# New front order, two blocks kept on the core, numbers read in groups and gates applied to returned rows in a routed feed-forward kernel

## Chip, cores and metric

One core of one Trainium2 chip runs the whole program. The metric is device time in microseconds (us) of one execution, the median of several runs.

## What is computed

The input x is 4 sequences of 512 tokens of 128 numbers (2048 tokens). A mixing layer and then a mixture of experts are applied, each as x + layernorm(layer(layernorm(x))).

```python
# mixing layer, on the normalised x: circular convolution with a key, decay over time, correlation with a key
bound = irfft(rfft(x) * rfft(bind_key))
hologram = einsum('ts,bsd->btd', decay_matrix, bound)        # decay_matrix: d ** (t - s) for t >= s
x + gate * irfft(rfft(hologram) * conj(rfft(unbind_key)))
# experts, on the normalised x, tokens flattened: the 2 of 8 experts with the highest probability
probs = softmax(xt @ router_w)
top_p, top_i = top_k(probs, 2)
for e in range(8):
    gate_e = sum(where(top_i == e, top_p, 0))
    out = out + gate_e[:, None] * (gelu(xt @ w1[e]) @ w2[e])  # w1: 128 x 512, w2: 512 x 128
```

## The kernel before, in words

Tokens stand in 16 tiles of 128 (4 per sequence). The kernel has three stages, and every engine has its own hand-written list of instructions; semaphores order them. What follows names the helper of each engine as the code does.

**Front.** The two convolutions are one 128x128 matrix, `mixt`/`mix_ps`, made from two Hankel matrices of the keys (`hankel`, loaded by ACT's queue; `h0c` is one of them less its mean). For sequence `s`, PE transposes the tiles (`turn_tokens`, L641), ACT copies the result (`turned`, L521), PE multiplies by the mix and the router (`through_mix`, L650, into `u_ps`), ACT scales that by 1/std (`scaled`, L530, L533, into `nmx`), and PE applies the decay (`through_time`, L663 and L665, into `ret_ps`). DVE takes statistics (`spread`, L811, L815), adds the residual (`residual`, L823 to L829, into `x1`), picks two experts for each token (`choose`, up to L866), and finds with PE's help (`ranks`, L672 to L678) the row of each pick in its expert's region in DRAM (`find_slots`, into `slot_of`). `one_over_std` gives the next norms' 1/std by Newton steps (L875 to L907; the last, `shift3`, releases ACT). ACT norms the rows (`normed`, L550, L554, into `rows`). The softmax weights are the gates: DVE gives exponents (`exponents`), ACT the exponential (`exps`, L539), and DVE the two gates (`gates`, L957 to L966), which before are written into column `GATE` of each row. POOL then scatters the rows, 128 at a time, to DRAM (`dispatch`, L476, tensor `slots_dram`): 8 indirect DMAs for a sequence, after it has waited for slots, gates and rows.

**Blocks.** Each expert's region is cut into blocks of 128 rows; 39 blocks hold every case. Which block comes when is a table that DVE makes in three parts (`early_table` for blocks 0 to 8 and 9 to 16, `late_table` for 17 to 38): `block_row` says where a block lies and `block_expert` whose it is. SP waits until all rows that a part can name are there (`dispatched`), reads a block's row number into a register (L363) and loads the block (L364, `xg`). Between parts 2 and 3, SP writes 8 blocks of zero rows behind the last row of each expert (`pad`, L367, L368), and part 3 waits for their landing. For block `i`, PE transposes the rows (`turn_rows`, L717), multiplies by w1 (`up`, L734) and by w2 (`down`, L746); ACT copies the transposed rows (`rows_out`, L581) and applies gelu (L587). PE's order in iteration `i` is `turn_rows(i+2)`, `up(i+1)`, `down(i)`. The w1 of a block is copied to a fixed place, by ACT for blocks 0 to 8 (L573, L574) and by DVE after that (`fetch`, L1106, L1109). The result is multiplied by the gate of its row while it is moved out of PSUM, by ACT (L606) or, for blocks 9 to 29, by DVE (L1136). POOL scatters it to DRAM by token (L495, `returned_dram`).

**End.** SP loads the returned pairs of rows in six pieces (`PIECES`, L400, `yk`), each when the blocks that can hold its tokens have been sent. DVE adds the two rows of a token (`put_together`, L1144, or with gates for the last sequence L1149 and L1154), takes statistics (L1158, L1161), computes 1/std (for the first three pieces itself, `early_one_over_std`; for the others POOL does, L452 and L460), normalises (`finish`, L1197) and adds `x1` (L1201). ACT and SP store the output.

## Time and profile before

| | us |
|---|---|
| median of 3 runs | 157.63 |
| lowest and highest | 156.81 and 158.37 |
| the profiled execution | 156.23 |
| its span, first to last instruction | 154.4 |
| PE busy | 116.4 |
| DVE busy | 90.4 |
| POOL busy | 85.3 |
| ACT busy | 74.4 |
| chain that ended last, share of PE | 32% |
| the same, DVE, DMA, SP's queue, POOL | 18%, 15%, 10%, 8% |

The profiled execution took 1.83 us more than the span of its instructions. Busy shares are means over three stages which have different limits, so the rows are read by stage. PE runs matmuls, PEld their weight loads, a letter q behind an engine is its sequencer. A transfer's row says when it was issued or how long it was under way.

### The profile page before, as it was taken

What the parts mean: (1) busy time and instruction counts of PE and PEld (TensorE: products, weight loads), DVE (VectorE), ACT (ScalarE), POOL (GpSimd) and SP (SyncE); (2) the same over time, 40 slices, a digit from 0 to 9 for tenths busy, and PEclk for the clock granted to TensorE, in tenths of its full rate; (3) what the DMA queues carried; (4) which work ended last, traced back from release to release, by engine and by line L of the source; (5) the groups of instructions that cost most, each with busy time, mean ns of one, the idle gap of its engine ahead of it and who ended that gap; (6) DMA issues with size and microseconds to landing.
All of it is one profiled execution on the core that took longest, in us unless ns stands there. A gap on an engine that the chain in (4) does not pass through costs nothing.

```text
span 154.4 us, 3643 instructions
## 1 busy us (share of the span) xinstructions
PE 116.4 (75%) x925; PEld 114.1 (74%) x925; DVE 90.4 (59%) x445; ACT 74.4 (48%) x192; POOL 85.3 (55%) x118
## 2 busy tenths in 40 slices
PE   7378986498970399999999249999999999980000
PEld 7377985497970299999999249999999999970000
DVE  1469368967899486559444302344444459899930
ACT  3032272915777395688546203666666466653000
POOL 7435434577277437737777777765555555552410
PEclk9956999659997558999999955999999999997555
DMA  2999930011111424114443334343336415139220
GB/s 45 258 371 401 370 76 0 0 52 52 41 37 54 103 70 103 55 34 99 115 125 103 90 97 109 105 107 103 86 92 176 164 38 170 34 104 259 54 63 0
DMA packets 19027, 17.04 MB, mean 110 GB/s; under 512 B 2512, under 2 KB 15824, under 8 KB 19008
## 3 DMA queue, kind: packets, MB, share of 16 engines
q1 hardware_dynamic: 14720, 11.20, 25.4%
q0 software_dynamic: 2272, 4.69, 9.2%
q10 hardware_dynamic: 2016, 0.92, 2.3%
q8 instruction: 8, 0.13, 0.4%
q14 instruction: 11, 0.09, 0.2%
HBM read 10.07 MB, written 6.73 MB: 109 GB/s over the span
## 4 chain that ended last, share of the span: by engine, by line
PE 32%; DVE 18%; DMA 15%; issue 10%; SPq 10%; POOL 8%; ACT 2%; ACTq 1%; POOLq 0%; DVEq 0%
PE ret_ps L746 10%; POOL slots_dram L476 6%; PE u_ps L734 5%; PE ret_ps L734 5%; PE ret_ps L665 4%; DMA hankel<-keys_dram 4%; DMA slots_dram<-rows,slot_of 3%; SPq L363 3%; DVE yk L1197 3%; DMA xg<-slots_dram 3%; DMA yk<-returned_dram 3%; SPq L367 2%; SPq L364 2%; PE ret_ps L663 2%; SPq L368 2%
## 5 line engine op out<-in xcount | busy, mean ns | idle before, releaser
L495 POOL DMA_INDIRECT returned_dram<-y,xg x39 | 37.8, 968 | 23.8 <-DVE y L1136 11.1
L746 PE MATMUL ret_ps<-w,hid_t 128*128 x312 | 42.9, 283 | 0.0
L476 POOL DMA_INDIRECT slots_dram<-rows,slot_of x32 | 31.3, 978 | 18.7 <-issue 7.9
L746 PEld LDWEIGHTS ret_ps<-w,hid_t 128*128 128x128 f32 x312 | 39.7, 199 | 0.1
L734 PE MATMUL u_ps<-xg_t,w_now 128*128 128x128 f32 x160 | 22.9, 290 | 0.0
L734 PE MATMUL ret_ps<-xg_t,w_now 128*128 128x128 f32 x152 | 21.7, 290 | 0.0
L734 PEld LDWEIGHTS u_ps<-xg_t,w_now 128*128 128x128 f32 x160 | 21.2, 206 | 0.0
L1109 DVE COPY w_now<-w 128x512 f32 x30 | 13.1, 435 | 13.5 <-issue 12.3
L1136 DVE TENSOR_SCALAR y<-ret_ps,xg 128x128 f32<-128x128 f32 x21 | 7.4, 351 | 22.0 <-PE ret_ps L746 21.9
L734 PEld LDWEIGHTS ret_ps<-xg_t,w_now 128*128 128x128 f32 x152 | 20.2, 206 | 0.0
L587 ACT ACTIVATE hid_t<-u_ps 128x512 f32<-128x512 f32 x20 | 11.9, 596 | 10.5 <-PE u_ps L734 10.0
L587 ACT ACTIVATE hid_t<-ret_ps 128x512 f32<-128x512 f32 x19 | 11.3, 596 | 10.5 <-PE ret_ps L734 10.5
L665 PE MATMUL ret_ps<-nmx,decay_m 128*128 128x136 f32 x80 | 13.8, 310 | 0.0
L665 PEld LDWEIGHTS ret_ps<-nmx,decay_m 128*128 128x128 f32 x80 | 12.5, 221 | 0.0
L452 POOL TENSOR_SCALAR ve<-mv 128x4 f32<-128x4 f32 (+2 forms) x10 | 1.9, 194 | 18.5 <-DVE mv L815 12.9
L663 PE MATMUL ret_ps<-nmx,delta 128*128 128x136 f32 x32 | 7.9, 334 | 5.1 <-DVE x L825 3.3
L530 ACT ACTIVATE nmx<-u_ps,rstd 128x144 f32<-128x144 f32 x16 | 5.7, 377 | 11.7 <-issue 5.2
L663 PEld LDWEIGHTS ret_ps<-nmx,delta 128*128 128x128 f32 x32 | 5.8, 224 | 5.8 <-DVE x L825 3.4
L717 PE MATMUL xt_ps<-delta,xg 128*128 128x128 f32 x20 | 5.9, 297 | 5.3 <-DMA xg<-slots_dram 5.3
L717 PE MATMUL u_ps<-delta,xg 128*128 128x128 f32 x19 | 5.6, 296 | 5.4 <-DMA xg<-slots_dram 5.4
L460 POOL TENSOR_TENSOR rstd<-ve,minus_half 128x4 f32<-128x4 f32 (+2 forms) x10 | 9.0, 899 | 0.8
L606 ACT ACTIVATE y<-ret_ps,xg 128x128 f32<-128x128 f32 x18 | 6.6, 367 | 5.4 <-PE ret_ps L746 5.4
(168 smaller groups left out, 184.0 us busy)
## 6 DMA issues: line engine op xcount, KB each, us to landing
xg<-slots_dram SPq DMA_DIRECT2D x39, 65.0 KB, 1.9
w<-w_dram SPq DMA_DIRECT2D x1, 2048.0 KB, 11.1
yk<-returned_dram SPq DMA_DIRECT2D x3, 512.0 KB, 4.3
x<-x_dram SPq DMA_DIRECT2D x4, 256.0 KB, 6.0
out_dram<-x ACTq DMA_DIRECT2D x3, 256.0 KB, 3.0
returned_dram<-y,xg POOLq DMA_INDIRECT x39, 3.0
slots_dram<-pads SPq DMA_DIRECT2D x8, 65.0 KB
slots_dram<-rows,slot_of POOLq DMA_INDIRECT x32, 2.3
```

Of the source, the lines that this page charges most:

```text
L460: pool.tensor_tensor(out=rstd[n][:, first:end], in0=ve[n][:, first:end], in1=minus_half[:, 0:end - first], op=ALU.pow).then_inc(rstd_done[ ...
L476: pool.indirect_dma_start(out=slots, out_offset=bass.IndirectOffsetOnAxis(ap=slot_of[:, t, k:k + 1], axis=0), in_=rows[:, t, k, :], in_off ...
L495: pool.indirect_dma_start(out=returned, out_offset=bass.IndirectOffsetOnAxis(ap=xg[i][:, ADDR:ADDR + 1].bitcast(I32), axis=0), in_=y[i][:] ...
L587: act.activation(hid_t[i % 2][:].rearrange("p c t -> p (c t)"), up_ps[i % 2], ACT.Gelu_apprx_tanh).then_inc(gelu_done, 1)
L606: act.activation(y[i][:], y_ps[i % 2][:, 0:D], ACT.Copy, scale=xg[i][:, GATE:GATE + 1]) \
L663: pe.matmul(ret_of(s, c), ident, nmx[s % 2][:, c, WD:], start=True, stop=False)
L665: mm = pe.matmul(ret_of(s, c), decay_m[:, P * (c - b):P * (c - b + 1)], nmx[s % 2][:, b, 0:WD], start=False, stop=b == c)
L717: pe.transpose(xgt_ps[i % 2][:, 0:P], xg[i][:, 0:D], ident).then_inc(xgt_mm, 1)
L734: mm = pe.matmul(up_ps[i % 2][:, P * c:P * (c + 1)], w1_now[i % W1_DEEP][:, P * c:P * (c + 1)], xg_t[i % 2][:], start=True, stop=True)
L746: mm = pe.matmul(y_ps[i % 2][:, 0:D], hid_t[i % 2][:, c, :], w2[:, bass.ds(e, 1), c, :].rearrange("p a f -> p (a f)"), start=c == 0, stop= ...
L1109: dve.tensor_copy(w1_now[i % W1_DEEP][:], w1[:, bass.ds(e, 1), :].rearrange("p a f -> p (a f)")) \
L1136: dve.tensor_scalar(y[i][:], y_ps[i % 2][:, 0:D], xg[i][:, GATE:GATE + 1], None, ALU.mult) \
```

## The change

The edits, by engine and place:

1. **Front of PE and ACT.** The transposes of sequence 0 come ahead of the matmuls on the keys, and ACT's copy of them ahead of its two copies of the mix. PE does `through_mix(2)` and `turn_tokens(3)` ahead of `through_time(1)`, and `through_mix(3)` ahead of `through_time(2)`. ACT scales sequence 2 and copies sequence 3 before it norms the rows of sequence 0. There are 14 warm-up products for 11 at the start, and 12 new ones behind `ranks(2)`. The router is loaded by POOL's queue instead of ACT's.
2. **Gates.** A row in DRAM has 129 numbers for 130; POOL no longer waits for gates. ACT does the three early exponentials behind `normed(2, 0)`, ahead of `rows_out(0)`; DVE computes the early gates behind `late_table` and applies them to the returned pairs (`put_together`, one multiply more for each piece). The results of blocks leave PSUM by plain copies.
3. **DVE's front.** `find_slots(0)` comes ahead of `exponents(0)`, the tables run without gates between their steps, and the row numbers of the pads are made ahead of the first w1 fetches.
4. **Numbers in groups.** SP, ACT and DVE read up to 8 (ACT 9) numbers by one load, and SP reads them before it waits for the rows. DVE fetches w1 up to two at a time and further ahead.
5. **ACT norms sequence 3** in iterations 4 and 5 for 5 and 6.
6. **Two blocks are not sent.** Blocks 37 and 38 stay in SBUF: PE adds their rows for the last tile with two one-hot matrices each (`sel`, made by DVE from the addresses). SP first clears the last tile's place in `returned_dram`. The last two pieces become one.

```diff
-PIECES = ((0, 4), (4, 8), (8, 12), (12, 14), (14, 15), (15, 16))
+PIECES = ((0, 4), (4, 8), (8, 12), (12, 14), (14, 16))
+LAST_TILE = TILES - 1
+SENT = blocks_before(LAST_TILE)
+KEPT = tuple(range(SENT, BLOCKS))
-WARMING = 11
+WARMING = 14
 WARMING_AGAIN = 20
+WARMING_LAST = 12
+GROUP = 8
-NORMED_AT = ((2, 1, 0), (3, 0, 5), (3, 1, 6))
+NORMED_AT = ((2, 1, 0), (3, 0, 4), (3, 1, 5))
...
+        def experts_of(engine, blocks):
+            _, values = nc.values_load_multi_w_load_instructions(
+                block_expert[0:1, blocks.start:blocks.stop], engines=[engine], min_val=0, max_val=E - 1)
+            return dict(zip(blocks, values))
...
+            sp.dma_start(returned[K * P * LAST_TILE:K * TOKENS, :].rearrange("(p k) d -> p k d", k=K),
+                         pads[:, 0:K, 0:D]).then_inc(cleared, 16)
...
             sp.wait_ge(table_done[1], 2)
+            found = rows_at(block_row, range(READY_STEPS[1], READY_STEPS[2]))
             wait_dispatched(2)
-            for i in range(READY_STEPS[1], READY_STEPS[2]):
-                load_block(i)
+            load_blocks(found)
             sp.wait_ge(pad_rows_done, 1)
-            for e in range(E):
-                pad(e)
+            for e, first in rows_at(pad_row, range(E)):
+                sp.dma_start(slots[bass.ds(first, P), :], pads[:, e, :]).then_inc(padded, 16)
             sp.wait_ge(table_done[2], 2)
+            found = rows_at(block_row, range(READY_STEPS[2], READY_STEPS[2] + GROUP))
             sp.wait_ge(spare_padded, 16)
             sp.wait_ge(padded, 16 * E)
             wait_dispatched(3)
-            for i in range(READY_STEPS[2], BLOCKS):
-                load_block(i)
+            load_blocks(found)
+            for first in range(READY_STEPS[2] + GROUP, BLOCKS, GROUP):
+                load_blocks(rows_at(block_row, range(first, min(first + GROUP, BLOCKS))))
...
                 pool.wait_ge(slots_done, s + 1)
-                if s < GATED_SEQS:
-                    pool.wait_ge(gates_done, K * (s + 1))
...
             turned(0)
+            act.wait_ge(mix_mm, 1)
+            act.activation(mixt[:], mixt_ps, ACT.Copy, scale=scalars[:, 0:1]).then_inc(mix_out, 1)
...
             turned(2)
-            exps(0)
+            scaled(2)
+            turned(3)
             normed(0, 0)
             normed(0, 1)
-            scaled(2)
-            turned(3)
             scaled(3)
             normed(1, 0)
-            exps(1)
             normed(1, 1)
...
+            normed(2, 0)
+            for s in range(EARLY_SEQS):
+                exps(s)
             rows_out(0)
-            normed(2, 0)
-            exps(2)
             rows_out(1)
...
             through_mix(1)
             turn_tokens(2)
-            through_time(1)
             through_mix(2)
             turn_tokens(3)
+            through_time(1)
             pe.wait_ge(consts, 3)
             ranks(0)
+            through_mix(3)
             through_time(2)
-            through_mix(3)
...
+            pe.wait_ge(sel_done, len(KEPT))
+            for n, i in enumerate(KEPT):
+                wait_y(pe, i)
+                for k in range(K):
+                    mm = pe.matmul(sel_ps[k], sel[n][:, k, :], y[i][:], start=n == 0, stop=n == len(KEPT) - 1)
...
+            fetched = W1_BY_ACT + W1_AHEAD
             for i in EVICT_DVE:
-                if i + W1_AHEAD < BLOCKS:
-                    fetch(i + W1_AHEAD)
+                for k in range(fetched, min(fetched + 2, i + W1_DEEP, BLOCKS)):
+                    fetch(k)
+                    fetched = k + 1
                 dve.wait_ge(down_mm, i + 1)
-                dve.tensor_scalar(y[i][:], y_ps[i % 2][:, 0:D], xg[i][:, GATE:GATE + 1], None, ALU.mult) \
-                    .then_inc(y_by_dve, 1)
+                dve.tensor_copy(y[i][:], y_ps[i % 2][:, 0:D]).then_inc(y_by_dve, 1)
...
+                        dve.tensor_tensor(out=pair, in0=pair, op=ALU.mult,
+                                          in1=gate[:, part:last, :].unsqueeze(3).broadcast_to([P, last - part, K, D])) \
+                            .then_inc(yk_gated, last - part)
...
+            def last_together():
+
+                dve.wait_ge(sel_mm, 1)
+                dve.wait_ge(last_sent, 1)
+                dve.scalar_tensor_tensor(out=yk[:, LAST_TILE, D:2 * D], in0=sel_ps[0],
+                                         scalar=gate[:, LAST_TILE, 0:1], in1=ff[:, LAST_TILE, :],
+                                         op0=ALU.mult, op1=ALU.add).then_inc(last_sent, 1)
```

In PE's list, between the transposes of sequence 2 and the ranking of sequence 0, this stood before (L641 turns tokens, `u_ps` is the mix, L663 and L665 are the decay):

```order
L641 MATMUL xt_ps<-delta,x 128x128 [waits xt_out,x_loaded2]
L641 MATMUL xt_ps<-delta,x 128x128 x3
L663 MATMUL ret_ps<-nmx,delta 128x136 [waits rx_done,nm_done]
L665 MATMUL ret_ps<-nmx,decay_m 128x136
...
L650 MATMUL u_ps<-wide,xt 128x144 [waits xw_out,nm_done,xt_out]
L650 MATMUL u_ps<-wide,xt 128x144 x3
L641 MATMUL xt_ps<-delta,x 128x128 [waits xt_out,x_loaded3]
L641 MATMUL xt_ps<-delta,x 128x128 x3
```

and now (the same helpers are L654, L663, L676 and L678 here):

```order
L654 MATMUL xt_ps<-delta,x 128x128 [waits xt_out,x_loaded2]
L654 MATMUL xt_ps<-delta,x 128x128 x3
L663 MATMUL u_ps<-wide,xt 128x144 [waits xw_out,nm_done,xt_out]
L663 MATMUL u_ps<-wide,xt 128x144 x3
L654 MATMUL xt_ps<-delta,x 128x128 [waits xt_out,x_loaded3]
L654 MATMUL xt_ps<-delta,x 128x128 x3
L676 MATMUL ret_ps<-nmx,delta 128x136 [waits rx_done,nm_done]
L678 MATMUL ret_ps<-nmx,decay_m 128x136
```

The mix of sequence 2 has moved ahead of the decay of sequence 1, which stands behind it in PE's order.

In SP's list, the first of the loads of blocks 9 to 16 stood so before (`ISA` are register operations):

```order
L363 TENSOR_LOAD block_row [waits dispatched2,table_done1]
L363 ISA x2
L364 ISA
L364 DMA xg<-slots_dram 128x130
L363 TENSOR_LOAD block_row
```

and so now:

```order
L366 TENSOR_LOAD block_row [waits table_done1]
L366 ISA x16
L395 ISA [waits dispatched2]
L395 DMA xg<-slots_dram 128x129
L395 ISA
```

One load and its sixteen register operations now stand ahead of the wait for the rows, and each transfer has one register operation left.

DVE's list, for the last tile, was before:

```order
L1149 TENSOR_SCALAR yk<-yk,einv 128x128 [waits yk_loaded5]
L1154 SCALAR_TENSOR_TENSOR yk<-yk,gate 128x128 [waits yk_gated]
L1158 BN_STATS st<-yk 128x6 [waits ff_done]
L1161 BN_AGGR mv<-st 128x2 [waits stats_done3]
L1197 TENSOR_SCALAR yk<-yk,mv,rstd 128x128 [waits rstd_done3]
L1201 TENSOR_TENSOR x<-yk,x 128x128 [waits x1_fixed,ff_normed]
```

and is now, from the pair of the last tile on:

```order
L1198 TENSOR_TENSOR yk<-yk,gate 128x256
L1202 TENSOR_TENSOR yk<-yk 128x128 [waits yk_gated]
L1212 SCALAR_TENSOR_TENSOR yk<-ret_ps,gate,yk 128x128 [waits last_sent,sel_mm]
L1216 SCALAR_TENSOR_TENSOR yk<-rank_ps,gate,yk 128x128 [waits last_sent]
L1186 BN_STATS st<-yk 128x6 [waits ff_done]
L1189 BN_AGGR mv<-st 128x2 [waits stats_done3]
L1254 TENSOR_SCALAR yk<-yk,mv,rstd 128x128 [waits rstd_done3]
```

Four products and sums stand where two stood, and the norms of tiles 12 to 14 now come behind the last tile's statistics.

## Rows read from the trace of the kernel before

**Rows 1.** The page: busy tenths of PE, and its granted clock, in 40 slices.
```profile
PE   7378986498970399999999249999999999980000
PEclk9956999659997558999999955999999999997555
```
**Rows 2.** Timeline of PE at three of its pauses (start, length, [idle before]).
```profile
8.28 0.77 PE L629 MATMUL ret_ps<-h0c,hankel 128*128 128x128 f32 x2 [2.98 <-DVE h0c L803]
...
29.31 0.79 PE L663 MATMUL ret_ps<-nmx,delta 128*128 128x136 f32 x2 [3.31 <-DVE x L825]
...
90.93 0.47 PE L717 MATMUL u_ps<-delta,xg 128*128 128x128 f32 x1 [4.89 <-DMA xg<-slots_dram]
```
**Rows 3.** Windows of 0.5 us: span, busy of five engines, clock, DMA.
```profile
7.50:8.00 0.50, 0.00 (x0) 0.00 (x0) 0.43 (x3) 0.00 (x0) 0.00 (x0) 0.61 1.03 210
...
28.00:28.50 0.50, 0.00 (x0) 0.00 (x0) 0.47 (x4) 0.47 (x2) 0.50 (x1) 0.59 0.00 0
```
**Rows 4.** Timeline of the front, PE, ACT and DVE.
```profile
12.30 2.13 PE L650 MATMUL u_ps<-wide,xt 128*128 128x144 f32 x8
...
23.80 1.14 PE L650 MATMUL u_ps<-wide,xt 128*128 128x144 f32 x8
...
28.78 0.18 DVE L823 TENSOR_TENSOR lr<-ret_ps,rstd 128x32 f32<-128x32 f32 x1
...
39.18 0.16 DVE L907 SCALAR_TENSOR_TENSOR shift<-mv,root 128x4 f32<-128x4 f32 x1
...
43.23 5.88 ACT L574 ACTIVATE w_now<-w 128x512 f32 x9 [1.18 <-DVE block_expert L1022]
...
54.55 1.28 ACT L594 ACT_TABLE_LOAD   x1
...
55.95 0.58 ACT L587 ACTIVATE hid_t<-u_ps 128x512 f32<-128x512 f32 x1
```
**Rows 5.** Timeline of POOL: the first scatters of sequences 1 and 2.
```profile
42.50 0.96 POOL L476 DMA_INDIRECT slots_dram<-rows,slot_of  x1 [2.61 <-DVE rows L966]
...
56.14 0.96 POOL L476 DMA_INDIRECT slots_dram<-rows,slot_of  x1 [3.79 <-DVE rows L966]
```
**Rows 6.** The chain that ended last, around block 17: start, length, what.
```profile
65.00 2.38 DMA slots_dram<-rows,slot_of
...
67.44 0.26 SPq L363
...
85.36 2.85 DMA slots_dram<-pads
```
**Rows 7.** Timeline of PE: `down` of blocks 14, 16 and 36.
```profile
84.98 1.06 PE L746 MATMUL ret_ps<-w,hid_t 128*128 x8
...
96.45 1.06 PE L746 MATMUL ret_ps<-w,hid_t 128*128 x8
...
134.37 1.06 PE L746 MATMUL ret_ps<-w,hid_t 128*128 x8
```
**Rows 8.** Timeline of DVE in the end.
```profile
131.19 0.69 DVE L1144 TENSOR_TENSOR yk<-yk 128x512 f32<-128x512 f32 x1
...
141.60 0.48 DVE L1149 TENSOR_SCALAR yk<-yk,einv 128x128 f32<-128x128 f32 x2
...
148.69 0.29 DVE L1201 TENSOR_TENSOR x<-yk,x 128x128 f32<-128x128 f32 x1
```
**Rows 9.** Lines of DVE by form: mean ns, idle before them.
```profile
L1109 DVE COPY w_now<-w 128x512 f32 x30 | 13.1, 435 | 13.5 <-issue 12.3 <-PE u_ps L734 1.2
...
L1065 DVE TENSOR_TENSOR seg_past<-seg_end,step_no 128x880 f32<-128x880 f32 x1 | 1.1, 1065 | 0.0
...
L1201 DVE TENSOR_TENSOR x<-yk,x 128x256 f32<-128x256 f32 x1 | 0.4, 426 | 0.0
```
**Rows 10.** SP's instructions of L363: count, then ns min/median/max.
```profile
L363 SPq TENSOR_LOAD <-block_row x39: 262/270/465, 49.0 to 112.5; - x39
L363 SPq FUSED_REGOPS  x39: 152/152/189, 49.5 to 112.8; - x39
```

More of the change, by code:

```diff
@@ L119, in build @@
         step_no = sb("step_no", [P, MOST])
+        last_addr = sb("last_addr", [P, K, P])
+        sel = [sb(f"sel{i}", [P, K, P]) for i in range(len(KEPT))]
         pads = sb("pads", [P, E + SPARE, ROW])
@@ L400, in _ @@
                 sp.dma_start(yk[:, first:end, :], back[:, first:end, :]).then_inc(yk_loaded[i], 16)
-            for i, (first, end) in list(enumerate(PIECES))[EARLY_PIECES:]:
+            for i, (first, end) in list(enumerate(STORED))[EARLY_PIECES:]:
                 sp.wait_ge(out_done, i + 1)
@@ L491, in _ @@
                             dispatch(CHUNKS * s + c, k)
-            for i in range(BLOCKS):
+            pool.wait_ge(cleared, 16)
+            for i in range(SENT):
                 wait_y(pool, i)
@@ L498, in _ @@
                     in_=y[i][:], in_offset=None).then_inc(y_sent[[i < b for b in BACK].index(True)], 16)
-            for first, end in PIECES[EARLY_PIECES:]:
+            for first, end in ROOTED:
                 one_over_std(3, first, end)
@@ L571, in _ @@
             act.wait_ge(w1_loaded, 16)
-            for i in range(W1_BY_ACT):
-                e = act.value_load(block_expert[0:1, i:i + 1], min_val=0, max_val=E - 1)
+            for i, e in experts_of(mybir.EngineType.Activation, range(W1_BY_ACT)).items():
                 act.activation(w1_now[i][:], w1[:, bass.ds(e, 1), :].rearrange("p a f -> p (a f)"), ACT.Copy) \
@@ L1098, in _ @@
             run(choose(0, chosen_from))
+            less_top(0)
+            run(spread(1, 1))
+            run(find_slots(0))
             run(exponents(0))
-            run(spread(1, 1))
-            run(gates(0))
-            run(find_slots(0))
+            expert = {}
             def fetch(i):
-                e = dve.value_load(block_expert[0:1, i:i + 1], min_val=0, max_val=E - 1)
+                if i not in expert:
+                    end = min(i + GROUP, FIRSTS[2] if i < FIRSTS[2] else BLOCKS)
+                    expert.clear()
+                    expert.update(experts_of(mybir.EngineType.DVE, range(i, end)))
+                e = expert[i]
                 if i >= W1_DEEP:
@@ L1189, in finish @@
             def finish(i):
-                first, end = PIECES[i]
+                first, end = STORED[i]
                 if i < EARLY_PIECES:
@@ L1202, in finish @@
                                   op=ALU.add).then_inc(out_done, 1)
-            for i in range(EVICT_DVE[-1] + W1_AHEAD + 1, BLOCKS):
-                fetch(i)
+            dve.wait_ge(gates_done, EARLY_SEQS)
             for i in range(EARLY_PIECES):
```

146 lines of the change are left out of this document (81 added, 65 removed).

## The prediction

> **What bounds the kernel now.** I read the page by stage first. PE's busy tenths fall to 2 or 1 in the first fifth, near slice 13 and near slice 23; from slice 15 on they are 9, and in the last four 0 [rows 1]. So the front is a chain over engines, the block loop is bound by PE, and the end has no PE in it. The timeline of PE gives the loop's pace: `down` of blocks 16 and 36 start 37.92 us apart, 1.896 us a block. Blocks 14 and 16 start 11.47 us apart where two blocks take 3.79: one hole costs 7.68 us [rows 7]. The chain of waits says why: the rows of sequence 2 have landed at 67.4; then SP loads 8 blocks and writes 8 pads, each behind its own number, from 67.44 to 85.36, 1.1 us apiece; the last pad lands at 88.2 [rows 6], and PE has block 17 at 90.93 [rows 2]. PE had waited 4.89 us, and its clock was then at half for some 5 us [rows 1, 2]. Third, the wait rows: POOL waited for gates ahead of sequences 1 and 2, 2.61 and 3.79 us [rows 5]. Last, DVE's end: from the landing of the third piece at 131.19 to 148.98 it hardly stops [rows 8]. All sums are against the profiled execution, 156.23 us (span 154.4 and 1.83 around it), which is 1.40 below the median of 157.63.
>
> **A, the start of the block loop, 2.6 us earlier.** I follow the new order. If the clock stays high: the mix of sequence 0 ended at 14.43, after transposes, copies and the key matmuls one behind the other [rows 4]. Now the transposes are done while PE would wait for the keys (it waited 2.98 us [rows 2]), and the keys' transfers start 0.4 earlier, since the router has left ACT's queue. From 7.9: key products 0.7, two handovers to ACT and DVE 1.2, four transposes 0.3, mix 1.14 (its row at full clock): 11.2. The decay of sequence 0 follows in 3.9, at 15.05. The order then costs something: the mix of sequence 2, ahead of the decay of sequence 1, needs ACT's copy, and ACT first scales sequence 1. Mix 1.14, ACT 2.45 and 0.61, mix 1.14, transposes 0.6, decay 3.6: 24.5, and DVE starts on sequence 1 at 26.85 for 28.78. From there DVE is the chain. Before, PE started the decay of sequence 2 at 29.31, at half clock, and DVE waited for it; now it is done by then, so DVE's `shift3` of sequence 1 comes at 35.5 for 39.3. ACT norms (2.7), and reads nine numbers ahead of its first w1 copy. One number is 0.27 and 0.15 [rows 10] and some 0.10 between; nine are 2.9 where one took 0.9. Copies of 5.88, norms 1.3, three exponentials 0.65 (moved ahead of `rows_out(0)`), two copies 0.6, the table 1.28 and gelu: the first gelu starts at 51.5 for 55.95 [rows 4], 4.4 earlier.
> The other end is the clock. In this order PE pauses 2.7 us while ACT scales sequence 1. In the trace the pauses of 2.98 and 3.31 us both lost the clock [rows 2]: it fell at 7.6 and 28.1, 2.3 and 2.1 us after their start [rows 3]. If it falls here, mix, transposes and decay take 8.1 for 5.3, decay 1 ends at 27.5, DVE is 1 us later than before and regains 1.7 at the decay of sequence 2, and the first gelu comes only 1.4 us earlier. If it is low only up to the first mix (small matmuls with pauses of about 1 us), 2.6. The pause is nearest to one that lost the clock, but the gain of the key part has its own row, so I take 2.6 and keep 1.4 and 4.4.
> The Trainium skill (TensorE: Matmul & The Clock Gate, Part 4: PE-mode transpose) says that transposes don't count as PE work for the clock. The trace has no stretch of transposes alone to show it; by that rule the moved transposes do not hold the clock and A lies between 1.4 and 2.6.
>
> **B, the hole, 7.7 us gone.** Two things move block 17. POOL starts sequence 1 when it is through with sequence 0, and sequence 2 when ACT has normed it ahead of the block loop, so the rows of sequence 2 land at 60.3 to 63 for 67.4. SP then needs 0.55 for each transfer (of the 1.1, 0.27 and 0.15 [rows 10] and some 0.13 go) and 2.4 for a group: 8 loads 4.4, numbers of the pads 2.4, 8 pads 4.4, landing 2.85 [rows 6]. That is 14.1 for 20.9, so 77.1 at the latest. Sequence 3's rows are the other condition: ranked behind block 2, normed from 61.6 to 64, scattered 8 by 1.265 (0.96 and the 0.30 between), landed by 77. Block 17 is there at 79 and PE wants it at 84: 5 us of cover. Without it each us late is a us lost, and beyond 2 the clock too. What is late next is ACT, below. The pads' numbers stand ahead of DVE's fetches and are in time.
> The Trainium skill (DMA: Bandwidth & Descriptors, Latency and other measured facts) gives `tensor_load` a floor of about 0.6 us; the rows show 0.27 on SP, so the trace doesn't agree. By the rule 7 loads of 8 saved give 4.2 us a group, by the rows 2.2; block 17 has cover by both and the sum stays.
>
> **C, ACT's norms of sequence 3, 0.75 us lost.** They stand one iteration earlier than before, but DVE's 1/std comes 2.4 us after PE's `ranks(3)`, which is bound to block 3. ACT reaches them about 0.5 us too early, and gelus 5 and 6 queue behind the wait and 1.3 us of norms each. Before, the same norms cost 0.3 us of PE. Bounds 0.3 and 1.2.
>
> **D, DVE's groups in the loop, 0.5 us lost.** A fetch is a copy of 0.43, and before it stood idle 0.41 on average for its single number [rows 9]. A pair of fetches without those costs some 1.0 and an eviction 0.35; with a group's 2.5 us between them the results of blocks 11 and 15 come about 0.4 and 0.5 us later than PE's `down` of 13 and 17 want them. If the sequencer reads ahead, none of it shows: 0 to 1.0. Plain copies for scaled ones, and the early gates (three times 0.6 us behind the table): hidden, since up to there DVE is more than 1 us ahead of `up(12)`.
>
> **E, the end, 1.8 us longer.** The third piece still comes at the same distance from block 30 and starts DVE's last chain. Its gates are a product of 128x1024: by 1065 ns for 880 [rows 9] 1.25 us. Pieces 0 and 1 pay the same, and two `sel` of 0.43, but between the last eviction and that landing, 8.6 us for 7.3. From 141.60 to 148.98 DVE took 7.38 us [rows 8]. Now, with 0.69 and 0.43 for 512 and 256 numbers [rows 8, 9]: tiles 12 and 13 1.97, tile 14 1.35, the last tile's pair 0.78, the two sums from PSUM 0.81, its statistics 0.53, three finishes 2.5: 7.94, 0.56 more. The two unsent blocks bring the last rows several us earlier (results at 138.65, PE's four products 1 us), but DVE isn't there: at 146. So they gain nothing in this order. Bounds 0.9 (half of the new multiplies hidden) and 2.5. The clearing transfer and the sends behind it lie beside the front.
>
> Sum: -2.6 - 7.7 + 0.75 + 0.5 + 1.8 = -7.25. 156.23 becomes 149.0, and the median 157.63 becomes 150.4.
>
> **Rivals.** (1) The clock falls in PE's new pause. For it: both near rows. Against: it fell only 2.1 us or more after a start, which leaves little of 2.7. A is 1.4: 151.6. (2) The clock stays high through the front and DVE's groups are hidden: 4.4 + 7.7 - 0.75 - 1.8 = 9.55 less, 148.1. For it: the pauses around the keys are short. (3) The hole stays, because another of block 17's conditions is as late as the pads: -2.6 + 0.75 + 0.5 + 1.8 = +0.45, 158.1. Against: no condition is later than 79. (4) The other side: DVE is late with every result. Two fetches and an eviction with single-number gaps would be 2.03 us, above PE's 1.896; the groups come on top, and PE's many short waits leave it at half clock, where a block costs some 1.6 more (of the hole's 7.68, 4.89 was the pause and the other 2.8 fell on less than two blocks [rows 2, 7]). From 5 such blocks all gain is lost; with the 9 blocks in which DVE fetches pairs it is 14.4, which gives 164.8. Against it: DVE may be two blocks late with a result before PE waits.
>
> **How the numbers follow.** Forecast 0.38, (1) 0.30, (2) 0.20, (3) 0.04, (4) 0.04, other 0.04. The range takes the ends of A to E: -10.9 gives 146.7 and -4.4 gives 153.2; with the runs' own spread of about 0.8, 146.0 to 154.0. About 1% is what a measurement of this kernel tells from no change. Faster 0.91: forecast, (1), (2) and a part of the rest; same 0.04: mostly (3); slower 0.05: (4) and a part of the rest.
>
> **What would show it.** Right: no PE pause over 1 us between blocks 2 and 38; blocks at 1.9 us; POOL never waiting for gates; the first load of block 17 near 77; the last DVE instruction about 12 us behind the last `down` (10.8 before), and `sel` products long done when DVE sums them. A is read from the first gelu: 53.3, with 51.5 and 54.6 for (2) and (1), and the clock in PE's pause near 17 to 20 us. Wrong: a hole near block 17, an eviction that `down` waits for in more than two blocks, or an end under 10.8 us, which would mean that the unsent blocks pay.

## The result, and the profile after

The changed kernel takes 146.81 us (median of 4 runs, 146.37 to 147.74) where the kernel before, on the same chip, takes 157.22 (155.16 to 158.37): a ratio of 0.942, 95% interval 0.930 to 0.954. The forecast was 150.4. The profiled execution took 147.24 us (span 145.5, granted clock 0.917 over the span); in the frame of the prediction's sum, which began at 156.23 and came to 149.0, that is 8.99 us less instead of 7.25.

The page's rows of the changed kernel, PE's busy tenths and the granted clock:

```profile
PE   6979399939967599999998998999999999950000
...
PEclk9999969995999869999999999999999999996555
```
Against [rows 1] the 0 at slice 13 and the 2 near slice 23 are gone: no stretch of the block loop is without PE any more. The clock still falls in the front, at slices 6, 10 and 14 to 15, each time for one or two slices where it was two to four.

I measure the 8.99 at four marks, each a row in both traces: the start of `down` of block 1 (59.81 before), of `down` of block 36 (134.37, [rows 7]), DVE's last end (148.98, [rows 8]) and the end of the execution. The timeline of PE after, `down` of blocks 1, 10, 18 and 36:

```profile
54.37 1.06 PE L767 MATMUL ret_ps<-w,hid_t 128*128 x8
...
71.98 1.06 PE L767 MATMUL ret_ps<-w,hid_t 128*128 x8
...
89.98 1.06 PE L767 MATMUL ret_ps<-w,hid_t 128*128 x8
...
124.39 1.06 PE L767 MATMUL ret_ps<-w,hid_t 128*128 x8
```
The block loop starts 5.44 us earlier. From block 1 to 36 it took 74.56 us and takes 70.02: 4.54 less. Pace would make it 66.36 (35 blocks of 1.896), so 3.66 us of pauses are left, and 2.83 of them stand between blocks 10 and 18 (18.00 for 15.17). The rest is 0.23 at block 3 (as before), 0.30 at blocks 6 and 7 (before, 0.29 one block later) and 0.27 at block 25, behind DVE's fourth group of reads. From `down` of block 36 to DVE's last end it was 14.61 and is 16.28: 1.67 more. Behind that, 0.68 less. Sum: -5.44 - 4.54 + 1.67 - 0.68 = -8.99. The forecast, on the same marks, was -2.6, -6.45, +1.8 and 0. So two terms were missed, in opposite directions: the start by 2.8 and the loop by 1.9. That the total came out near is in part luck.

**The front.** Timeline of PE after, from its warm-up to the mix of sequence 2:

```profile
4.70 1.84 PE L644 MATMUL ret_ps<-warm_src 128*128 128x128 f32 x12
6.62 0.63 PE L654 MATMUL xt_ps<-delta,x 128*128 128x128 f32 x4
7.22 0.46 PE L700 MATMUL ret_ps<-h0c,hankel 128*128 128x128 f32 x2
...
9.00 1.20 PE L663 MATMUL u_ps<-wide,xt 128*128 128x144 f32 x8
...
18.32 1.61 PE L663 MATMUL u_ps<-wide,xt 128*128 128x144 f32 x8 [2.64 <-ACT xt L541]
```
The pause of 2.98 us ahead of the keys [rows 2] is gone: the longer warm-up and the transposes lie in it, and the keys come at 7.22 for 8.28. The mix of sequence 0 ends at 10.20 for 14.43. Then comes the pause that the prediction spoke of, 2.64 us, and the clock does fall. Windows after (span, busy of five engines, clock, DMA):

```profile
18.50:19.00 0.50, 0.50 (x5) 0.50 (x6) 0.50 (x5) 0.00 (x0) 0.00 (x0) 1.00 1.06 291
19.00:19.50 0.50, 0.50 (x5) 0.50 (x4) 0.47 (x4) 0.00 (x0) 0.00 (x0) 0.55 1.02 280
22.00:22.50 0.50, 0.50 (x4) 0.50 (x4) 0.07 (x1) 0.50 (x4) 0.00 (x0) 0.54 0.62 106
22.50:23.00 0.50, 0.50 (x6) 0.50 (x6) 0.13 (x1) 0.50 (x2) 0.00 (x0) 1.00 0.36 57
```
It fell 0.7 us after PE had begun again and stayed at the lower of its two levels, 1.2 GHz, for 3.4 us. What leads to the first gelu is in these rows of DVE and ACT after:

```profile
27.27 0.19 DVE L850 TENSOR_TENSOR lr<-ret_ps,rstd 128x32 f32<-128x32 f32 x1
...
35.45 0.16 DVE L934 SCALAR_TENSOR_TENSOR shift<-mv,root 128x4 f32<-128x4 f32 x1
...
46.67 0.16 DVE L934 SCALAR_TENSOR_TENSOR shift<-mv,root 128x4 f32<-128x4 f32 x1
```
```profile
41.59 4.79 ACT L595 ACTIVATE w_now<-w 128x512 f32 x9 [3.32 <-issue]
46.86 0.88 ACT L570 ACTIVATE rows<-x,shift,root 128x128 f32<-128x128 f32 x2 [0.49 <-DVE shift L934]
47.77 0.42 ACT L574 ACTIVATE rows<-rows 128x256 f32<-128x256 f32 x1
...
48.89 1.28 ACT L616 ACT_TABLE_LOAD   x1
50.19 0.20 ACT L616 ACTIVATE warm<-scalars 128x1 f32<-128x1 f32 x1
50.30 0.58 ACT L608 ACTIVATE hid_t<-u_ps 128x512 f32<-128x512 f32 x1
```
DVE's `shift` of sequence 1 comes at 35.45 for 39.18 [rows 4] and that of sequence 2 at 46.67 for 50.41; ACT stands ready for the latter (it waits 0.49 us), and the gelu follows 3.63 us behind it, where before it was 5.54 behind. There ACT had first waited for block 0's rows, in this row of before:

```profile
52.76 0.28 ACT L581 ACTIVATE xg_t<-xt_ps 128x128 f32<-128x128 f32 x1 [3.65 <-PE xt_ps L717]
```

**DVE's numbers.** The chain that ended last runs over PE in the loop, with two pieces of DVE. The first, after:

```profile
59.87 0.16 DVE shift L934
60.11 1.91 issue
62.02 0.22 DVEq L361
62.35 0.19 DVEq L361
...
64.00 0.18 DVEq L361
64.35 0.40 issue
...
65.10 0.76 DVE w_now L1142 x2
...
72.85 0.54 DVE w_now L1142
73.43 1.16 PE u_ps L755 x8
```
DVE reads eight numbers (L361), 4.64 us without a copy, ahead of its first three fetches; behind them stands the late table, and block 12's weights are late for `up`. The second group comes at 77.9 and the third at 86.7, and each time PE waits for a result that is queued behind it:

```profile
79.00 1.15 PE L767 MATMUL ret_ps<-w,hid_t 128*128 x8 [0.55 <-DVE y L1174]
...
87.57 1.15 PE L767 MATMUL ret_ps<-w,hid_t 128*128 x8 [0.48 <-DVE y L1174]
```
These are `down` of blocks 13 and 17, which wait for the results of blocks 11 and 15. Over the pace of 1.896, blocks 11 and 12 lose 0.61 us, 13 and 14 lose 1.05, 17 and 18 lose 1.15.

**The end.** Timeline of DVE after:

```profile
121.44 1.22 DVE L1198 TENSOR_TENSOR yk<-yk,gate 128x1024 f32<-128x1024 f32 x1 [1.73 <-DMA yk<-returned_dram]
...
133.31 0.69 DVE L1198 TENSOR_TENSOR yk<-yk,gate 128x512 f32<-128x512 f32 x1
...
137.27 0.35 DVE L1212 SCALAR_TENSOR_TENSOR yk<-ret_ps,gate,yk 128x128 f32<-128x128 f32 x1
137.66 0.35 DVE L1216 SCALAR_TENSOR_TENSOR yk<-rank_ps,gate,yk 128x128 f32<-128x128 f32 x1
...
140.38 0.29 DVE L1258 TENSOR_TENSOR x<-yk,x 128x128 f32<-128x128 f32 x1
```
From the landing of the third piece to the last end it is 19.23 us, where [rows 8] give 17.79. It splits at the last gates' first product (133.31; 141.60 before): 11.87 us up to it for 10.41, and 7.36 behind it for 7.38. PE's products with `sel` are done by 129.35, and DVE takes them up at 137.27.

### The profile page after: what moved, and what is told of

The parts are those of the page before. It is cut to its first block, busy times and chain, and to the rows that moved or that the text cites. A ratio compares the mean times of both kernels' runs of the same rounds, so it can differ in the third digit from the quotient of the medians.

```text
span 145.5 us, 3649 instructions
## 1 busy us (share of the span) xinstructions
PE 117.2 (81%) x963; PEld 113.9 (78%) x963; DVE 92.0 (63%) x447; ACT 71.9 (49%) x192; POOL 86.8 (60%) x117
## 4 chain that ended last, share of the span: by engine, by line
PE 34%; DVE 33%; issue 8%; DMA 5%; DVEq 3%; ACT 3%; POOL 0%; POOLq 0%
PE ret_ps L767 14%; PE ret_ps L755 7%; PE u_ps L755 7%; DVE yk L1254 3%; DMA yk<-returned_dram 3%; DVEq L361 3%; DVE st L838 3%; PE ret_ps L678 2%; DMA returned_dram<-y,xg 2%; DVE yk L1198 2%; DVE st L1186 1%; DVE mv L842 1%; DVE x L852 1%; DVE yk L1202 1%; PE xt_ps L738 1%
## 5 line engine op out<-in xcount | busy, mean ns | idle before, releaser
L767 PE MATMUL ret_ps<-w,hid_t 128*128 x312 | 42.1, 279 | 1.0 <-DVE y L1174 1.0
L767 PEld LDWEIGHTS ret_ps<-w,hid_t 128*128 128x128 f32 x312 | 38.7, 195 | 1.5 <-issue 1.4
L755 PE MATMUL u_ps<-xg_t,w_now 128*128 128x128 f32 x160 | 21.5, 277 | 1.9 <-ACT xg_t L602 1.6
L1142 DVE COPY w_now<-w 128x512 f32 x30 | 12.8, 447 | 14.4 <-issue 11.0
L755 PEld LDWEIGHTS u_ps<-xg_t,w_now 128*128 128x128 f32 x160 | 19.5, 192 | 2.3 <-issue 1.7
L755 PEld LDWEIGHTS ret_ps<-xg_t,w_now 128*128 128x128 f32 x152 | 19.3, 199 | 0.0
L608 ACT ACTIVATE hid_t<-u_ps 128x512 f32<-128x512 f32 x20 | 11.9, 596 | 11.5 <-PE u_ps L755 11.5
L1174 DVE COPY y<-ret_ps 128x128 f32<-128x128 f32 x21 | 6.0, 286 | 14.4 <-PE ret_ps L767 14.3
L678 PE MATMUL ret_ps<-nmx,decay_m 128*128 128x136 f32 x80 | 13.7, 309 | 0.0
L678 PEld LDWEIGHTS ret_ps<-nmx,decay_m 128*128 128x128 f32 x80 | 12.4, 220 | 0.0
L570 ACT ACTIVATE rows<-x,shift,root 128x128 f32<-128x128 f32 x12 | 5.3, 489 | 7.6 <-DVE shift L934 7.4
L676 PE MATMUL ret_ps<-nmx,delta 128*128 128x136 f32 x32 | 7.5, 322 | 0.6 <-ACT nmx L550 0.6
L628 ACT ACTIVATE y<-ret_ps 128x128 f32<-128x128 f32 x18 | 5.0, 277 | 5.7 <-PE ret_ps L767 5.7
L602 ACT ACTIVATE xg_t<-xt_ps 128x128 f32<-128x128 f32 x20 | 5.5, 274 | 4.2 <-PE xt_ps L738 3.6
L644 PE MATMUL xt_ps<-warm_src 128*128 128x128 f32 x64 | 7.6, 276 | 0.0
```

Of the source, the lines that this page charges most:

```text
L608: act.activation(hid_t[i % 2][:].rearrange("p c t -> p (c t)"), up_ps[i % 2], ACT.Gelu_apprx_tanh).then_inc(gelu_done, 1)
L644: pe.matmul(where, warm_src[:], warm_src[:], start=True, stop=True)
L676: pe.matmul(ret_of(s, c), ident, nmx[s % 2][:, c, WD:], start=True, stop=False)
L678: mm = pe.matmul(ret_of(s, c), decay_m[:, P * (c - b):P * (c - b + 1)], nmx[s % 2][:, b, 0:WD], start=False, stop=b == c)
L755: mm = pe.matmul(up_ps[i % 2][:, P * c:P * (c + 1)], w1_now[i % W1_DEEP][:, P * c:P * (c + 1)], xg_t[i % 2][:], start=True, stop=True)
L767: mm = pe.matmul(y_ps[i % 2][:, 0:D], hid_t[i % 2][:, c, :], w2[:, bass.ds(e, 1), c, :].rearrange("p a f -> p (a f)"), start=c == 0, stop= ...
```

## The experiments

Each was timed in 5 rounds beside the kernel before on its own chip (medians there 155.7 to 156.9), so the ratios to the kernel before are what is compared: the changed kernel's is 0.942, and 0.01 is 1.6 us. Where a profile is used, the mark in it is named. A profile shows one execution, and the front differs between executions (see run 7).

**1. DVE reads its numbers singly.**
```diff
-                    end = min(i + GROUP, FIRSTS[2] if i < FIRSTS[2] else BLOCKS)
+                    end = i + 1
```


> The changed kernel, but DVE reads the number of each fetch by itself, just ahead of it, as in the kernel before. Theory 1 (from the trace of the changed kernel: `down` of blocks 10 and 18 start 18.0 us apart where eight blocks take 15.2, and DVE's two groups of reads stand in that stretch): the groups cost 2.8 us of the path, single reads give back 2 to 3 us, so about 144.3 where the changed kernel has 146.8. Theory 2 (the prediction's term D): 0.5 us, so 146.3. Theory 3: pairs of fetches with single reads are longer than a block, DVE falls behind and the kernel is slower than 147.5.

Measured: 143.98 us (142.48 to 144.41), ratio 0.919 (0.913 to 0.925). Theory 1 holds. In its profile `down` of blocks 10 and 18 start 72.26 and 87.43, 15.17 us apart, which is PE's pace to the last digit, and DVE never makes PE wait. The fetches by form, of this run and then of the changed kernel:

```profile
L1142 DVE COPY w_now<-w 128x512 f32 x30 | 12.8, 427 | 13.4 <-issue 11.9 <-PE u_ps L755 1.5
```
```profile
L1142 DVE COPY w_now<-w 128x512 f32 x30 | 12.8, 447 | 14.4 <-issue 11.0 <-PE u_ps L755 3.4
```
The figure behind "issue" is not the whole. The 11.0 us stand in three pieces (4.64, 2.62 and 3.74); the fourth group's is in the 3.4 that the row puts down to PE:

```profile
100.42 0.43 DVE L1142 COPY w_now<-w 128x512 f32 x1 [3.36 <-PE u_ps L755]
```
The product that this fetch waits for, `up` of block 21, ended at 93.94, long before DVE fell idle at 97.06, and the group's load starts at 96.8: it is reading too. So DVE stands idle ahead of its fetches for 14.4 us in four pieces, and for 13.4 (11.9 and 1.5) in thirty of 0.4 to 0.5: by this measure grouping saved DVE nothing. What hurt is that the four stand in one piece each, in front of results that PE wants. In this execution the front was slower than in that of the changed kernel (first gelu at 51.60), so the loop gave back more than the medians' difference of 2.8: from `down` of block 1 to that of block 36 it took 66.98 us for 70.02.

**2. ACT reads its nine numbers singly.**
```diff
-            for i, e in experts_of(mybir.EngineType.Activation, range(W1_BY_ACT)).items():
+            for i in range(W1_BY_ACT):
+                e = experts_of(mybir.EngineType.Activation, range(i, i + 1))[i]
```


> The changed kernel, but ACT reads the number of each of its nine w1 copies by itself. Theory 1: the group of nine (3.3 us without a copy) is on the path to the first gelu, its copies of 4.79 us become 5.9 with the reads between them, and some 1.3 us are given back: 145.5. Theory 2: the first gelu waits for something else (the rows of sequence 0, the table) and the time stays at 146.8.

Measured: 147.25 us (145.80 to 147.41), ratio 0.938 (0.932 to 0.945). Theory 2: the first gelu starts at 50.28 for 50.30. The group of reads is not on the path, and the row says what is:

```profile
39.29 5.77 ACT L596 ACTIVATE w_now<-w 128x512 f32 x9 [1.00 <-DVE block_expert L1052]
46.84 0.88 ACT L570 ACTIVATE rows<-x,shift,root 128x128 f32<-128x128 f32 x2 [1.78 <-DVE shift L935]
```
ACT is done with its copies 1.3 us earlier and waits that much longer for DVE's `shift` of sequence 2. In the changed kernel that wait is 0.49 us: so much slack the group of reads has, and no more.

**3. SP reads its numbers singly.** `rows_at` becomes a generator that reads one number just ahead of each transfer:
```diff
-            _, values = nc.values_load_multi_w_load_instructions(
-                table[0:1, part.start:part.stop], engines=[mybir.EngineType.SP], min_val=0, max_val=E * REGION - P)
-            return zip(part, values)
+            for j in part:
+                yield j, nc.sync.value_load(table[0:1, j:j + 1], min_val=0, max_val=E * REGION - P)
```


> The changed kernel, but SP reads each number just ahead of its transfer, as before. Theory 1: the early scatter of sequence 2 has already filled the hole, SP's 16 transfers at 1.1 us from 60.1 end near 78, the pads land near 81, block 17 near 83.5, when PE wants it: no more than 0.5 us lost, 147.0 to 147.5. Theory 2: it is the grouping that fills the hole; without it PE has a pause over 2 us at block 17 and the time is 149 or more.

Measured: 147.20 us (145.82 to 147.83), ratio 0.941 (0.934 to 0.947). The time is theory 1's, but PE does wait for block 17:

```profile
82.05 0.33 PE L737 MATMUL u_ps<-delta,xg 128*128 128x128 f32 x1 [1.16 <-DMA xg<-slots_dram]
```
`down` of blocks 14 and 15 are 3.28 us apart, 1.38 over the pace; and the wait for DVE's result at block 17, 1.15 over the pace in the changed kernel, is not there, since DVE caught up meanwhile. The two share their time.

**4. Only SP's groups, in the kernel before** (`rows_at`, `load_blocks` and the order of SP's program taken over, nothing else). It ran twice; the first profile is of its slowest execution.

> The kernel before with one part of the change: SP reads its numbers in groups of 8 and ahead of its waits. Theory 1: the grouping alone brings the pads' landing from 88.2 to about 81.5 and block 17 to about 84, the hole of 7.7 us goes: 149.5 for 157.2. Theory 2: the rows of sequence 2 still land at 67.4, so a part of the hole stays: 152 to 154. Theory 3: nothing moves, because another transfer is as late: 157.

> The same kernel as in run before_sp_groups (the kernel before with SP's numbers in groups), for a profile of a more usual execution: its profiled one took 151.6 us, the median was 147.4. Theory 1: the front is 2 us shorter in the usual execution (the clock in PE's pause near 29 to 32), the first gelu starts near 56 and block 17 is loaded before PE wants it: 147 to 148, and the hole with its half clock cost 7.7 us and more. Theory 2: the median of 147.4 was a matter of that chip and comes out near 149.5.

Measured: 147.44 us (145.56 to 151.63), ratio 0.938 (0.930 to 0.945); again 148.62 us (145.69 to 151.79), ratio 0.954 (0.943 to 0.965). The median over the 13 executions is 147.7. Theory 1 of the first holds in kind (the hole goes by this alone), and the gain, 9 us by the medians, is above the 7.7 that I gave it. For the second neither theory's number came: 148.62 lies between the two, and the first gelu of its profile is at 53.5 and not near 56. The profiles show where the spread comes from: the front decides it. Mix of sequence 0 and first gelu of the execution of 151.63, then of that of 145.69:

```profile
13.20 2.13 PE L654 MATMUL u_ps<-wide,xt 128*128 128x144 f32 x8
...
58.16 0.58 ACT L591 ACTIVATE hid_t<-u_ps 128x512 f32<-128x512 f32 x1
```
```profile
11.11 2.13 PE L654 MATMUL u_ps<-wide,xt 128*128 128x144 f32 x8
...
53.54 0.58 ACT L591 ACTIVATE hid_t<-u_ps 128x512 f32<-128x512 f32 x1
```
The first gelus are 4.62 us apart, of the 5.94 between the times; most of the rest is a pause of 1.08 us for block 17, in the slower one only. Of the 4.62, 2.09 lie ahead of the mix and 2.30 between it and the mix of sequence 1 (8.33 us for 6.03), since there the decay of sequence 0 ran at half pace in the slower one (0.66 us a row for 0.40). The clock's record shows 1.00 in that stretch, so here the products' lengths tell it and not the record. With the first gelu where [rows 4] have it, at 55.95, it would be 148.1 by the one and 149.4 by the other, 7 to 8 us under 156.23. So the hole was worth what the prediction said, within the spread, and the front of the kernel before moves by several us from one execution to the next.

**5. The keys first, as before.** `pe.wait_ge(keys_loaded, 32)` to the product with `cmat` again stand ahead of `turn_tokens(0)`, and ACT's two copies of the keys' products ahead of `turned(0)`; the longer warm-up and the router's new queue stay.

> The changed kernel, but PE multiplies the keys and the router ahead of the transposes of sequence 0, and ACT copies the keys' products ahead of those transposes, as in the kernel before. Theory 1: the transposes behind the keys delay the mix of sequence 0 by some 2 us, and all of it reaches the first gelu: 148.8 where the changed kernel has 146.8. Theory 2: from sequence 1 on DVE's own chain sets the front, so the delay is swallowed: 147.0 or less.

Measured: 147.36 us (146.17 to 148.24), ratio 0.947 (0.940 to 0.953). Nearer to theory 2, whose bound it misses by 0.36; against the changed kernel no difference can be told (the intervals overlap). The mix of sequence 0 starts at 9.76 for 9.00, yet the first gelu at 49.93 for 50.30, since this execution also kept its clock in the later pause (the mix of sequence 2 took 1.25 for 1.61 us). So the order of the keys is worth 0.76 us at its place and nothing that shows at the end. The mix came 2.5 us earlier than in [rows 4] with the order of before: in the rest of the new front, with the warm-up of 28 matmuls for 22 (ending at 7.28 in this run, 5.29 before) and the keys' transfers without the router ahead of them, the clock is at 1.00 where [rows 3] had 0.61 and then 0.50. These two were not taken apart.

**6. The decay of sequence 1 first, as before.**
```diff
-            through_mix(2)
-            turn_tokens(3)
             through_time(1)
+            through_mix(2)
+            turn_tokens(3)
```


> The changed kernel, but PE does the decay of sequence 1 ahead of the mix of sequence 2, as in the kernel before. Theory 1: PE needs not wait 2.64 us for ACT's copy of sequence 2, the decay of sequence 1 ends near 22 for 24.9, DVE starts on sequence 1 some 2 us earlier, and the first gelu comes 1 to 2 us earlier: 145 to 145.8. Theory 2: the mix and decay of sequence 2 come later by the same, DVE waits there and the time is 147 to 148.

Measured: 143.99 us (143.78 to 144.58), ratio 0.924 (0.919 to 0.930). Theory 1, and more, though the interval only just ends where that of the changed kernel begins. PE fills the pause with the decay, the clock stays at 1.00 up to 24 us, DVE comes to sequence 1 at 24.66 for 27.27, and the first gelu is at 47.91 for 50.30.

```profile
19.57 1.14 PE L663 MATMUL u_ps<-wide,xt 128*128 128x144 f32 x8
...
23.78 1.25 PE L663 MATMUL u_ps<-wide,xt 128*128 128x144 f32 x8 [1.35 <-ACT xt L541]
```
These are the mixes of sequences 2 and 3. Theory 2 feared for them, but the one is 1.25 us later and the other 1.17 earlier than in the changed kernel, and DVE takes up sequence 2 only at 35.70.

**7. The pause filled.**
```diff
             turn_tokens(2)
+            warm_up(12, rank_bank[:, 0, 0:P])
             through_mix(2)
```


> The changed kernel with 12 more products of the warm-up's kind between the transposes and the mix of sequence 2, so that PE is busy in the pause of 2.64 us before that mix (their result is never read). Theory 1: the clock falls there because PE pauses, the fall costs the decay of sequence 1 and with it DVE 1 to 2 us; now it stays high, DVE's `lr` of sequence 1 starts near 26 for 27.3 and the time is 145 to 145.8. Theory 2: the fall costs nothing of the end, or PE's filling is as long as the pause and delays the mix: 146.8 or more.

Measured: 145.84 us (144.60 to 146.93), ratio 0.938 (0.930 to 0.946). The profile has theory 1's mechanism: the mix starts at 18.31 for 18.32, the clock of 19.0 to 22.5 is 1.00, DVE's `lr` of sequence 1 starts at 25.59 for 27.27, the first gelu at 48.58 for 50.30. The fall cost the changed kernel's execution 1.7 us. The intervals of the medians overlap, so of the time alone I can only say that it is not slower.

That the filling is what kept the clock, this one profile can't show. The unfilled pause of 2.64 us stands in seven profiles, and in two of them, of runs 3 and 5, the clock stays at 1.00 through it and the decay behind it. The mix of sequence 2 in run 1 and in run 3:

```profile
18.31 2.29 PE L663 MATMUL u_ps<-wide,xt 128*128 128x144 f32 x8 [2.64 <-ACT xt L541]
```
```profile
18.57 1.25 PE L662 MATMUL u_ps<-wide,xt 128*128 128x144 f32 x8 [2.64 <-ACT xt L540]
```
From the start of this mix to DVE's `lr` of sequence 1 it is 7.3 us where the clock stays (runs 3, 5 and 7), 8.95 where it falls behind the mix's start (runs 2, 8, 9 and the changed kernel), and 10.3 in run 1, where it had fallen at 17.7, still in the pause. So the fall costs 1.7 us in the one case and 3.0 in the other.

**8. All blocks sent** (`SENT = BLOCKS`, pieces (12, 14), (14, 15), (15, 16), the last put together behind `finish(4)` as before; no `sel`, no clearing transfer).

> The changed kernel, but all 39 blocks are sent and read back, the last two pieces apart, as in the kernel before; nothing is multiplied by `sel`. Theory 1 (the prediction's term E: DVE's chain sets the end, the last rows are there before it wants them): no change, 146.4 to 147.2. Theory 2: the unsent blocks shorten the end, without them the last piece is waited for and the time is 148.5 or more.

Measured: 147.43 us (146.43 to 148.47), ratio 0.947 (0.940 to 0.954). From `down` of block 36 to DVE's last end it is 16.26 us (123.40 to 139.66) where the changed kernel has 16.28: theory 1's mechanism, with a median 0.2 above its bound and an interval that overlaps the changed kernel's. The end behind it is 0.7 us longer. The unsent blocks gain that at most.

**9. No gates on the first three pieces.**
```diff
+                        if i >= EARLY_PIECES:
...
                             pair = yk[:, part:last, :].rearrange("p t (k d) -> p t k d", k=K)
```


> The changed kernel without the multiplication of the first three pieces by their gates (these rows of the output lack the gates). Theory 1 (term E): the products of pieces 0 and 1 lie in DVE's idle time and only that of the third piece, 1.25 us, is on the path: 145.5. Theory 2: DVE catches up while it waits for the exponentials of sequence 3 or the last landing: 146.8. Theory 3: all three are on the path, 3.7 us: 143.1.

Measured: 145.95 us (144.80 to 146.17), ratio 0.935 (0.929 to 0.941). From the third piece's landing to DVE's last end 17.89 us (121.10 to 138.99) for 19.23: 1.34, theory 1's single product. The intervals of the medians overlap, so this rests on the trace.

**10. Both losses undone** (the edits of 1 and 6 together).

> The changed kernel with two of its parts undone: DVE reads the number of each fetch by itself, and PE does the decay of sequence 1 ahead of the mix of sequence 2. Theory 1: the two losses stand in different places (blocks 10 to 18, and the front) and add up: 2.8 and 2.8 us below the 146.8 of the changed kernel, 141.2. Theory 2: the earlier front meets another bound (the scatter of POOL, block 17), and half of one gain is lost: 142.5 or more.

Measured: 140.57 us (140.41 to 141.68), ratio 0.907 (0.900 to 0.913): the two add up. `down` of blocks 8 and 36 start at 64.59 and 117.68, 28 blocks of 1.896: PE waits for nothing there.

**11. ACT takes a part of the end** (on top of 10; DVE makes one row of shifts, ACT normalizes 8 tiles, DVE adds piece 1 behind `put_together(3)` and piece 2 behind the last tile's statistics).
```diff
+            for t in range(4, EARLY_TILES):
+                act.activation(ffn[:, t, :], ff[:, t, :], ACT.Identity, bias=end_shift[:, t:t + 1],
+                               scale=rstd[3][:, t:t + 1]).then_inc(ff_by_act, 1)
```


> The kernel of run single_time1 (140.6 us) with the end changed: ACT, which is idle there, normalizes the tiles of the second and third piece (8 of 12), DVE works out one row of shifts for it, adds the residual of these pieces later and starts on the gates of sequence 3 earlier. Theory 1 (term E, the end is DVE's own chain): DVE does its tail (7.35 us from the gates' first product) from 124.1 for 126.6 and two additions of 0.6 in between: 1.25 us less, 139.3. Theory 2: DVE then waits for the landing of the last rows or for ACT, and the time stays above 140.2.

Measured: 139.78 us (139.01 to 140.36), ratio 0.900 (0.894 to 0.905). From `down` of block 36 to DVE's last end 15.04 us (118.42 to 133.46) for 16.27 (117.68 to 133.95) in run 10: the 1.2 are there. The medians differ by 0.8 and the intervals overlap, since `down` of block 36 came 0.74 us later in this execution than in that of run 10; the last stores took no longer (4.6 us from DVE's last end to the span's, for 4.9). So the mechanism is shown by the trace and the gain only as a likely one. DVE now reaches the gates before ACT's exponential is there:

```profile
124.06 3.17 ACT L640 ACTIVATE yk<-yk,end_shift,rstd 128x128 f32<-128x128 f32 x8
124.18 0.19 DVE L995 TENSOR_REDUCE esum<-ex 128x4 f32<-128x32 f32 x1 [0.86 <-ACT ex L562]
```

## Why the prediction was right or wrong

**The total.** 150.4 was 3.6 above the median, inside the range, and faster was the likeliest side. It came that near partly by luck, since two misses cancel. Of the 3.6, 1.74 is the profiled sum's miss, which hides two larger ones of opposite sign; the other 1.8 lies between profile and median (the profiled execution of before was 1.40 under the median that I projected to, that of after 0.43 over its own).

**A, the start: -5.44 for -2.6, the largest miss.** It wasn't the choice between the two ends that failed, for both lay short. With a high clock I had the first gelu 4.4 us earlier, and in run 7 it is 7.4 earlier (48.58 for 55.95); with a fall I had 1.4, and it is 5.65. The rival of a clock that falls came true in its condition: the clock fell around PE's new pause in five of seven profiles. Its price of 2.8 us holds for run 1 (3.0), but in the changed kernel's own profile the fall cost 1.7. What the sum had wrong is this.

First, the longer warm-up: `WARMING` 11 to 14 stands in the diff and not in the sum. With it PE is busy until the keys are there, the clock stays high, and the mix of sequence 0 ends at 10.20 where I had 11.2. Run 5 shows that the order adds only 0.76 of the 3.3 by which the mix starts earlier; warm-up and queues make the rest, and they were not taken apart. Second, ACT's copies. I put nine reads ahead of them and still kept the row of 5.88 us [rows 4], which has the single reads between the copies. Behind the group they take 4.79 (run 2, single again: 5.77). So I had ACT done with them near 47.7 (51.5 less the 3.83 us behind them) and made it the chain to the first gelu; it is done at 46.38, and the chain is DVE's up to `shift` of sequence 2, at 46.67. Third, DVE's row. I had the `shift` of sequence 1 at 35.5 by a high clock, and it came at 35.45 by a clock that fell: that match is luck, for with the high clock of run 7 it is 33.77. The key part explains about 1.0 of these 1.7 us; for the other 0.7 no cause was tried.

Behind the `shift` of sequence 2, ACT is quicker by 1.9 us than before (3.63 for 5.54). There it had waited 3.65 us for PE to have turned block 0's rows, and did the norms of sequence 2 behind that. The sum had this stretch, at 3.83. SP loads block 0 at 44.4 for 49; that POOL no longer waits for gates is the likely reason and was not tried.

**B, the hole: gone, and worth 7.7.** Run 4 shows that the grouped reads alone do it, and run 3 that without them the rest of the change nearly does, with 1.4 us over PE's pace left at block 15. That it is the moved gates in this rest was not tried by themselves. So there were two cures for one hole, and the sum rightly counted it once. Block 17's load is issued at 76.35 where I had 77.1; with 2.1 us to land and PE turning its rows at 82.13 its cover was 3.6 us, not 5.

**C, the norms of sequence 3: nothing for +0.75.** They cost PE 0.30 us over the pace, and before it was 0.29; I let the gelus queue behind a wait of 0.5 us for DVE's 1/std, and ACT came to it only 0.1 us early (norms at 60.07, `shift` from 59.87 to 60.03). Even the lower bound was too high.

**D, DVE's groups: +3.1 for +0.5 (2.83 and the 0.27 at block 25), mis-sized.** The places were right: `down` of blocks 13 and 17 waited for the results of 11 and 15, by 0.55 and 0.48 us where I had 0.4 and 0.5. But each such wait cost 1.05 and 1.15 us with the block behind it. I took 2.5 us for a group of eight; it is 4.64 in the first and 2.62 to 3.74 in the others. And I did not look at what stands behind the first group: three fetches, the late table, and the fetch that `up` of block 12 needs, 0.61 us. The bound of 1.0 was no bound. Run 1 gives 2.8 by the medians, and its trace has none of these pauses. This was the slower rival's mechanism in small; its price of half clock did not come (0.9 and more in the page's slices there).

**E, the end: +1.67 for +1.8.** The total is right, and so are the third piece's gates (1.34 in run 9, forecast 1.25), nothing from the unsent blocks as far as DVE goes (run 8), and `sel` products done 8 us before they are used. The longer tail that I counted, 0.56 us, isn't there: 7.36 us where I had 7.94 and the kernel before 7.38. In its place the third piece landed 0.23 later against `down` of block 36, and the stretch up to the last gates grew by 1.46. The 0.7 us that are saved behind DVE's last end had no term.

**What would show it.** POOL never waits for gates (a wait of 3.25 us is for ACT's rows of sequence 3): right. No PE pause over 1 us in the loop: right. Not more than two results that `down` waits for: right. First gelu 53.3: wrong, 50.3, below even the value of rival (2). Last DVE instruction 1.2 us farther behind the last `down`: 1.7, by the mark of block 36.

## What to carry to other kernels

Where an engine's in-order queue carries both preparation and something that another engine waits for, gathering small costs in one place can be dearer than leaving them scattered: price the largest piece against the slack at its place, not the sum. Of each reordering ask which pause it opens and what could fill it. Here one call moved by two lines was worth 2.8 us, as much as the grouped reads on DVE had cost. Where a part is taken out of a measured stretch, as the single reads were, take it out of the stretch's length too. And list every constant in a diff, the warm-up's length too, before choosing a value between two bounds.

## What the runs showed of the hardware

A grouped read of numbers into registers gains nothing over single reads on DVE (14.4 us of idle time for 13.4, run 1). DVE's queue after, and that of run 1 (count, then ns min/median/max):

```profile
L361 DVEq TENSOR_LOAD <-block_expert x4: 1465/1946/2092, 59.9 to 96.8; - x4
```
```profile
L361 DVEq TENSOR_LOAD <-block_expert x30: 298/306/547, 60.2 to 103.7; - x30
```
Eight numbers in 1.95 us are 0.24 a number, where one alone is 0.31, and each still needs its own register instruction (183 ns). On ACT nine took 0.97 us, on SP eight between 0.55 and 2.02. The Trainium skill (Runtime: NRT & Kernel Launch, Instruction fetch mechanics) gives such loads from HBM about 200 ns per register even in bulk; these come from another memory, and DVE's 0.24 is near it, ACT's 0.11 is not. The floor of about 0.6 us that the prediction cites from the Trainium skill (DMA: Bandwidth & Descriptors, Latency and other measured facts) is contradicted again, by the 0.31 of DVE.

The same pause of PE, 2.64 us behind the same work, did not bring the same clock. Of seven profiled executions it fell in the pause in one (at 17.7), behind it in four (at 18.9 to 19.8), and stayed in two. A single profile can't tell what such a pause costs.

The front of the kernel before, where the clock falls around the products of the keys, differs by 4.6 us between two executions of one program. In the runs where the clock holds there, the first gelu lies between 49.65 and 51.60 with the pause of 2.64 us (runs 1 to 3, 5, 8, 9 and the changed kernel). The spread of a kernel's times goes the same way: 6 us in run 4, both times, 1.4 to 2.1 in those runs, and 0.8 to 1.4 in runs 6, 10 and 11, where the decay fills that pause. That the clock is the whole of it is not shown.
